# Where the weights of a 14-matrix layer and its experts are cast: GpSimd and SBUF, or one DMA from DRAM to DRAM

## The chip, the cores and the metric

One Trainium2 chip, all 8 NeuronCores. Each core computes one of the 8 sequences on its own; nothing passes between cores. The metric is the device time in microseconds (us) of the slowest core.

## The reference, cut to what matters

x has 8 sequences of 4096 rows of 1024 values; the weights are float32.

```python
# layer part 1, gated recurrence, on xn = layernorm(x)
xp    = silu(xn @ W_in.T)
alpha = sigmoid(xp @ W_alpha.T + b_alpha)
beta  = sigmoid(xp @ W_beta.T + b_beta)
v     = tanh(xp @ W_v.T + b_v)
h_t   = alpha_t * h_{t-1} + beta_t * v_t          # scan over the 4096 rows
x     = x + (h * silu(h)) @ W_out.T
# layer part 2 on x0 = layernorm(x)
hn  = rmsnorm(x0)
q   = (hn @ Wq + bq)                              # 16 heads of 64
k,v = split((hn @ Wdown + bdown) @ Wup + bup)
att = softmax(q_row . k_row / 8)                  # over the 16 heads of the same row
x1  = x0 + (att @ v) @ Wo + bo
h2  = rmsnorm(x1)
gate = softmax(h2 @ Wg + bg)                      # 8 experts
out = x + x1 + sum_e gate_e * (h2 @ We[e])
```

## The kernel before, in words

A core goes through its 4096 rows in 8 tiles of 512 rows. The matmuls run in bfloat16, and the weights do not fit in SBUF, so they are streamed from DRAM for every tile as *units* of 128x4096 bfloat16 (1.05 MB): 14 *main* units (W_in 0 and 1; alpha, beta and v 2 to 7; W_out 8 and 9; Wq 10 and 11; Wo 12 and 13) and 16 *expert* units. In the host's array `wall` they are float32, 2.1 MB each. The bfloat16 copies are made on the chip, during the first two tiles, and kept in the DRAM array `wscr`.

A tile's stages on TensorE (PE) are: t1 (transposes, L423), W_in (L442), the gates alpha, beta and v (L457, 24 chunks of 8 matmuls), W_out (L471), transposes (L484), Wdown (L492), Wq (L503) with Wup (L519), attention in 16 turns (`score` L532, transposes L555 and L558, products L568), Wo (L585), transposes (L599), gating (L606), and then t1 of the next tile. The experts of tile t-1 are computed as filler inside tile t: `ec(t, n)` on PE does n of the 64 blocks of 8 matmuls (L402), four blocks for each expert unit, and DVE adds each block to the output (L756). Tile 0 has no such filler. After tile 7 all 64 blocks of its experts run alone.

Each engine has one program in a fixed order, written out by hand, and waits on semaphores:

- **SP** issues the loads of x, the loads of main units `load_m` (L175, three buffers `wm`) and of expert units `load_e` (L187, two buffers `we`) from `wscr`, and the stores of the output.
- **POOL** (GpSimd) does the casting. `ld` fetches half a main unit in float32 (1.05 MB) into one of five staging places (two in xs, one in h2T, two in we). `cm(u)` (L304) casts both halves into `wm`, from where PE uses them in tile 0, and stores the unit to `wscr` (L313). It may overwrite a buffer only when PE is through with unit u-3. `lq` fetches a quarter of an expert unit into staging, and `eq` (L323) casts one, with a store (L325) and the next fetch (L285). In between POOL has two jobs for the compute: `rec(t, mc)`, which turns tanh into the sigmoid alpha (L334, 0.5 a + 0.5) before DVE's scan (L830) and copies the last column of h into `hcar` behind it (L336); and `pnorm(t, j)`, which scales the softmax in the attention's turn j (L340).
- **ACT** has the activations (tanh L659 to L665, silu L669, exp L711), and **DVE** the rest: L823 and the scan L830, the product L818, the softmax maximum L880, the copies out of PSUM L906 and L917.

The order on POOL is: the loads and casts of units 0 to 13, with `rec(0, ..)` among them; 4 quarters after unit 10 and 4 after unit 12; unit 13; then one quarter in each of tile 0's 16 attention turns; 24 quarters in one run; `rec(1, 0..7)`; and the last 16 quarters in tile 1's attention turns.

## Time and profile before

| what | value |
|---|---|
| three runs | 2191.55, 2195.59, 2197.11 us (median 2195.59) |
| the profiled execution, its own time | 2188.92 us |
| its span, slowest core (6) | 2187.3 us; the other cores 2165.8 to 2183.3 |
| TensorE clock granted, mean | 0.952 of 2.4 GHz |
| busy: PE, DVE, ACT, POOL | 89%, 55%, 33%, 19% |
| DMA | 367.86 MB, 168 GB/s over the span |

The profiled execution lies 6.7 us under the median of the three runs. Busy shares are means over a first sixth of the program, in which weights are cast, and the rest, in which they are only streamed; the views by stretch keep these apart. Times in the rows count from the start of the span. On core 6 the stage W_in begins at 43.1 us in tile 0, at 323.9 in tile 1, at 615.8 in tile 2, at 857.9 in tile 3 and at 1099.3 in tile 4.

### The profile page before, as it was taken

The numbers are of one execution on the slowest core, as the hardware profiler recorded it, in microseconds if no ns is written. First come the engines' busy times: TensorE is split into PE (matmuls) and PEld (weight loads), VectorE is DVE, ScalarE is ACT, GpSimd is POOL, SyncE is SP. The second block draws the span as 40 slices with busy tenths as digits, with TensorE's granted clock in tenths as the row PEclk, the third lists the DMA queues.
The fourth block names the chain that finished last, engine by engine and source line by source line (L and its number), as shares of the span: only waits on it lengthen the run. The fifth ranks groups of instructions, "written<-read, shape, count | busy, mean of one in ns | idle before, by whom it ended". The sixth has DMA issues, their size and how long they took to land.

```text
span 2187.3 us, 33374 instructions; the slowest of 8 cores (2165.8 to 2187.3 us)
## 1 busy us (share of the span) xinstructions
PE 1949.6 (89%) x11303; PEld 916.3 (42%) x11520; DVE 1195.9 (55%) x1991; ACT 714.3 (33%) x1841; POOL 417.8 (19%) x529
## 2 busy tenths in 40 slices
PE   2853466798999999999999999999999999999899
PEld 1321232344444444444444444444444444444444
DVE  3343440576446764577546854577537754576444
ACT  2223331352333533344233423353243433342200
POOL 4545654215200110102010110102010200111000
PEclk9976568899999999999999999999999999999999
DMA  9999899449554235433363336343453334423344
GB/s 285 271 263 255 214 218 257 154 146 238 189 201 170 102 127 173 178 135 116 141 206 135 119 114 218 136 148 116 157 190 135 120 132 173 154 97 117 116 154 154
DMA packets 62890, 367.86 MB, mean 168 GB/s; under 512 B 7731, under 2 KB 7859, under 8 KB 28406
## 3 DMA queue, kind: packets, MB, share of 16 engines
q1 hardware_dynamic: 41974, 270.92, 35.8%
q0 software_dynamic: 20752, 94.79, 16.2%
q8 instruction: 98, 1.61, 0.3%
q14 instruction: 66, 0.54, 0.1%
HBM read 317.86 MB, written 48.23 MB: 167 GB/s over the span
## 4 chain that ended last, share of the span: by engine, by line
PE 76%; DMA 13%; POOL 6%; issue 3%; DVE 1%; ACT 0%; DVEq 0%; SPq 0%; POOLq 0%; ACTq 0%
PE bank L402 36%; PE bank L457 13%; DMA wscr<-cvo 7%; PE bank L503 5%; PE bank L442 4%; PE bank L471 4%; PE bank L585 4%; DMA we<-wscr 2%; POOL cvo L323 2%; DMA h2T<-wall 2%; POOL wm L304 2%; PE bank L558 1%; PE bank L532 1%; PE bank L519 1%; PE bank L568 1%
## 5 line engine op out<-in xcount | busy, mean ns | idle before, releaser
L402 PE MATMUL bank<-we,h2T 128*128 128x512 bf16 x3954 | 922.8, 381 | 20.7 <-DVE gat L958 6.5
L756 DVE SCALAR_TENSOR_TENSOR xs<-bank,gat,xs 128x512 f32<-128x512 f32 x512 | 383.9, 750 | 447.5 <-PE bank L402 436.2
L402 PEld LDWEIGHTS bank<-we,h2T 128*128 128x128 bf16 x4096 | 387.7, 98 | 441.8 <-issue 29.1
L457 PE MATMUL bank<-F,wm 128*128 128x512 bf16 x1504 | 337.9, 384 | 47.5 <-ACT R L659 35.5
L340 POOL TENSOR_TENSOR pb<-pb,sml 128x512 bf16<-128x512 bf16 x128 | 133.3, 1042 | 727.4 <-DVE sml L888 726.9
L711 ACT ACTIVATE pb<-bank,sml 128x128 bf16<-128x128 f32 x512 | 180.7, 366 | 264.0 <-DVE sml L880 264.0
L457 PEld LDWEIGHTS bank<-F,wm 128*128 128x128 bf16 x1536 | 151.3, 99 | 233.0 <-issue 56.6
L823 DVE SCALAR_TENSOR_TENSOR R<-R 128x512 f32<-128x512 f32 x64 | 46.5, 727 | 181.1 <-ACT R L665 181.1
L471 PE MATMUL bank<-wm,F 128*128 128x512 bf16 x503 | 113.5, 384 | 18.2 <-POOL wm L304 17.7
L503 PE MATMUL bank<-F,wm 128*128 128x512 bf16 x503 | 122.1, 383 | 7.2 <-POOL wm L304 6.8
L334 POOL TENSOR_SCALAR R<-R 128x512 f32<-128x512 f32 x64 | 39.6, 619 | 463.7 <-ACT R L659 463.6
L830 DVE TENSOR_TENSOR_SCAN R<-R,hcar 128x512 f32<-128x512 f32 x64 | 82.2, 1284 | 73.7 <-POOL R L334 68.3
L585 PE MATMUL bank<-wm,F 128*128 128x512 bf16 x496 | 120.6, 383 | 1.9 <-DVE F L917 1.1
L867 DVE TENSOR_SCALAR kt<-bank,cphs 64x512 bf16<-64x512 f32 x128 | 89.6, 738 | 42.5 <-PE bank L519 42.3
L442 PE MATMUL bank<-F,wm 128*128 128x512 bf16 x503 | 111.4, 379 | 0.8
L723 ACT ACTIVATE tm<-R,sml 128x1024 bf16<-128x1024 f32 x32 | 36.7, 1148 | 223.2 <-DVE R L923 223.2
L711 ACT ACTIVATION_READ_ACCUMULATOR pb<-bank,sml 128x1 f32 x512 | 104.4, 204 | 0.0
L659 ACT ACTIVATE R<-bank,cpfs 128x512 f32<-128x512 f32 x64 | 44.0, 687 | 175.0 <-DVE F L818 132.4
L906 DVE COPY ptv<-bank 128x768 bf16<-128x768 bf16 x128 | 68.5, 535 | 59.6 <-PE bank L558 58.6
L694 ACT ACTIVATE qt<-bank,cphs 64x512 bf16<-64x512 f32 x128 | 87.5, 684 | 41.2 <-PE bank L503 38.7
L923 DVE SCALAR_TENSOR_TENSOR R<-xs,sml,bank 128x512 f32<-128x512 f32 x64 | 47.8, 748 | 80.0 <-PE bank L589 80.0
L555 PE MATMUL bank<-idbs,R 64*128 64x64 bf16 x512 | 38.0, 197 | 59.9 <-POOL pb L340 59.9
(97 smaller groups left out, 1843.1 us busy)
## 6 DMA issues: line engine op xcount, KB each, us to landing
we<-wscr SPq DMA_DIRECT2D x128, 1024.0 KB, 4.9
wm<-wscr SPq DMA_DIRECT2D x98, 1024.0 KB, 5.7
we<-wall POOLq DMA_DIRECT2D x16, 1024.0 KB, 10.3
xs<-wall POOLq DMA_DIRECT2D x32, 512.0 KB, 7.5
h2T<-wall POOLq DMA_DIRECT2D x32, 512.0 KB, 7.9
wscr<-cvo POOLq DMA_DIRECT2D x64, 256.0 KB, 6.2
out<-xs SPq DMA_DIRECT2D x32, 512.0 KB, 4.2
wscr<-wm POOLq DMA_DIRECT2D x14, 1024.0 KB, 14.1
```

Of the source, the lines that this page charges most:

```text
L340: gp.tensor_tensor(pb[j % 3][:, :].rearrange("p (g n) -> p g n", n=128), pb[j % 3][:, :].rearrange("p (g n) -> p g n", n=128), sml[:, RS + ...
L402: mm = pe.matmul(b[:, :], hT[:, kc * 512 + tb * 128:kc * 512 + (tb + 1) * 128], we[ui % NE][:, kc * 512:(kc + 1) * 512], start=(kc == 0), ...
L442: mm = pe.matmul(bk[4 + mc % 2][:, :], w[:, (mc % 4) * 1024 + kc * 128:(mc % 4) * 1024 + (kc + 1) * 128], F1[:, kc * 512:(kc + 1) * 512], ...
L457: mm = pe.matmul(bk[(mc % 2) * 3 + j][:, :], w[:, (ci % 4) * 1024 + kc * 128:(ci % 4) * 1024 + (kc + 1) * 128], F2[:, kc * 512:(kc + 1) * ...
L471: mm = pe.matmul(bk[u % 4][:, :], F1[:, kc * 512 + tb * 128:kc * 512 + (tb + 1) * 128], (w1 if half else w0)[:, kc * 512:(kc + 1) * 512], ...
L503: mm = pe.matmul(bk[mc % 2][:, :], w[:, (mc % 4) * 1024 + kc * 128:(mc % 4) * 1024 + (kc + 1) * 128], F2[:, kc * 512:(kc + 1) * 512], star ...
L585: pe.matmul(bk[u % 4][:, :], F1[:, kc * 512 + tb * 128:kc * 512 + (tb + 1) * 128], (w1 if half else w0)[:, kc * 512:(kc + 1) * 512], start ...
L694: r = s.activation(out=qv[:, :, off:off + 8], in_=bk[mc % 2][64 * hl:64 * hl + 64, :].rearrange("p (g i) -> p g i", i=8), func=AF.Identity ...
L711: r = s.activation(out=pb[j % 3][:, g * 128:(g + 1) * 128], in_=bk[j % 2][:, g * 128:(g + 1) * 128], func=AF.Exp, bias=sml[:, MX + (j % 3) ...
L756: v.scalar_tensor_tensor(dst, bk[6 + k % 2][:, :], gat[(t - 1) % 2][:, tb * 8 + e:tb * 8 + e + 1], dst, OP.mult, OP.add).then_inc(v_ec, 1)
L830: v.tensor_tensor_scan(hb[mc % 2], ta[mc % 2], tb_[mc % 2], hcar[:, mc:mc + 1], OP.mult, OP.add).then_inc(v_sc, 1)
L867: v.tensor_scalar_add(kv[:, :, hd * 8:hd * 8 + 8], b[0:64, :].rearrange("p (g i) -> p g i", i=8), cph[:, 16 + hd:17 + hd]).then_inc(v_k, 1)
```

## The change

- The experts are no longer cast by POOL. `ce(e)` is a single DMA that POOL issues, from `wall` (float32, DRAM) to `wscr` (bfloat16, DRAM), one for each of the 16 units. SP's `load_e` waits for that unit's own semaphore.
- These 16 are issued at fixed places: 0 before main unit 13 and 1 behind it; 2 to 5 in tile 0's attention turns 1, 5, 9 and 13; 6 when tile 0's Wo is done; 7 to 11 when PE is at given places of tile 1 (W_in, gates twice, W_out, Wq); 12 to 15 in tile 1's attention turns 2, 6, 10 and 14.
- POOL casts main units alone, always through the five staging places.
- 0.5 a + 0.5 moves from POOL to DVE, ahead of L823. The copy into `hcar` moves from POOL to ACT, ahead of the silu. The waits on POOL for both are gone.
- SP fetches the small constants ahead of x. POOL issues one half load, and the next four only when the third of x's four blocks has landed. x of tile 2 is fetched at the start of tile 1.

```diff
@@ sp_prog
+        sync.dma_start(out=cpf[:, :], in_=cpf_d).then_inc(s_c1, 16)
+        sync.dma_start(out=cph[:, :], in_=cph_d).then_inc(s_c1, 16)
+        sync.dma_start(out=idb[:, :], in_=idb_d).then_inc(s_c1, 16)
         for b in range(NB):
             sync.dma_start(out=xs[0][:, b * D:(b + 1) * D],
                            in_=xin[b * 128:(b + 1) * 128, :]).then_inc(s_xb[b], 16)
-        sync.dma_start(out=cpf[:, :], in_=cpf_d).then_inc(s_c1, 16)
...
             if idx < NEU:
-                sync.wait_ge(s_wq[0], 32 * (idx + 1))
-                sync.wait_ge(s_wq[1], 32 * (idx + 1))
+                sync.wait_ge(s_ce[idx], 16)
...
             if t == 2:
-                sync.wait_ge(c_ce, 48)
+                sync.wait_ge(c_cm, 2 * NMU)
...
-            if 3 <= t + 1 < NT:
+            if 2 <= t + 1 < NT:
                 load_x(t + 1)
@@ pool_prog
+        def ce(e):
+            u = NMU + e
+            gp.dma_start(out=wscr[u * 128:(u + 1) * 128, :],
+                         in_=wall_d[u * 128:(u + 1) * 128, :]).then_inc(s_ce[e], 16)
...
-        for h in range(5):
-            ld(h)
+        ld(0)
         gp.memset(R3[0:96, 0:1024], 0.0)
         gp.memset(one3[:, :], 1.0)
         gp.memset(bo3[:, :], 0.0)
         gp.memset(hcar[:, :], 0.0).then_inc(g_set, 1)
-        for u in range(3):
-            cm(u)
-        for u in range(3, 10):
+        gp.wait_ge(s_xb[2], 16)
+        for h in range(1, 5):
+            ld(h)
+        for u in range(13):
             cm(u)
...
-            for mc in ((0,), (1,), (2, 3), (4,), (5, 6), (7,), ())[u - 3]:
-                rec(0, mc)
-        cm(10)
-        eq(4)
-        cm(11)
-        cm(12)
-        eq(4)
+        ce(0)
         cm(13)
+        ce(1)
         for j in range(16):
             pnorm(0, j)
-            eq(1)
-        eq(24)
-        for t in range(1, NT):
-            for mc in range(NCH):
-                rec(t, mc)
+            if j % 4 == 1:
+                ce(2 + j // 4)
+        gp.wait_ge(p_wo, 8)
+        ce(6)
+        gp.wait_ge(p_win, 8 + 2)
+        ce(7)
+        gp.wait_ge(p_abv, 24 + 4)
+        ce(8)
+        gp.wait_ge(p_abv, 24 + 16)
+        ce(9)
+        gp.wait_ge(p_wout, 8 + 2)
+        ce(10)
+        gp.wait_ge(p_wq, 8 + 4)
+        ce(11)
+        for j in range(16):
+            pnorm(1, j)
+            if j % 4 == 2:
+                ce(12 + j // 4)
+        for t in range(2, NT):
             for j in range(16):
                 pnorm(t, j)
@@ act_prog
                 if mc >= 1:
                     s.wait_ge(v_sc, t * 8 + mc)
+                    s.activation(out=hcar[:, mc - 1:mc], in_=hb[(mc - 1) % 2][:, 511:512], func=AF.Copy)
@@ dve_prog
             for mc in range(NCH):
+                v.wait_ge(a_abv, t * 24 + mc * 3 + 1)
+                v.tensor_scalar(ta[mc % 2], ta[mc % 2], 0.5, 0.5, OP.mult, OP.add)
                 v.wait_ge(a_abv, t * 24 + mc * 3 + 3)
                 v.scalar_tensor_tensor(tb_[mc % 2], tb_[mc % 2], 1.0, tv[mc % 2], OP.add, OP.mult)
...
-                v.wait_ge(g_al, t * 8 + mc + 1)
-                if t > 0 or mc >= 2:
-                    v.wait_ge(g_hc, t * 8 + mc - 1 if mc >= 2 else t * 8)
```

What the two programs have on POOL, from unit 12 to the first turn of tile 0's attention. Before (L304 casts main halves, L323 expert quarters, L340 is `pnorm`; in brackets the semaphores waited for):

```order
L304 CAST wm<-we 128x2048 [waits p_wout,s_cv9,s_ld3]
L279 DMA we<-wall 128x2048 [waits c_cm]
L304 CAST wm<-we 128x2048 [waits s_ld4]
L279 DMA we<-wall 128x2048 [waits c_cm]
L313 DMA wscr<-wm 128x4096
L323 CAST cvo<-h2T 128x1024 [waits s_lq4,s_wq0]
L325 DMA wscr<-cvo 128x1024 [waits c_ce]
L285 DMA h2T<-wall 128x1024
...
L304 CAST wm<-we 128x2048 [waits p_wq,s_cv10,s_ld3]
L304 CAST wm<-we 128x2048 [waits c_cm,s_ld4]
L313 DMA wscr<-wm 128x4096 [waits c_cm]
L340 TENSOR_TENSOR pb<-pb,sml 128x512 [waits v_rs]
```

The same place in the changed program (L278 is the cast, L282 the store, L286 is `ce`, L291 is `pnorm`):

```order
L278 CAST wm<-we 128x2048 [waits p_wout,s_cv9,s_ld4]
L278 CAST wm<-xs 128x2048 [waits c_cm,s_ld0]
L282 DMA wscr<-wm 128x4096 [waits c_cm]
L286 DMA wscr<-wall 32x16384
L278 CAST wm<-xs 128x2048 [waits p_wq,s_cv10,s_ld1]
L278 CAST wm<-h2T 128x2048 [waits c_cm,s_ld2]
L282 DMA wscr<-wm 128x4096 [waits c_cm]
L286 DMA wscr<-wall 32x16384
L291 TENSOR_TENSOR pb<-pb,sml 128x512 [waits v_rs] x2
```

Four quarters with their semaphores s_lq and s_wq are gone from between units 12 and 13, and an instruction that waits for nothing stands there; it is built as 32 rows of 16384 elements.

On DVE, one column chunk of the gate stage in tile 0. Before (L823 beta times v, L830 the scan, L818 the product):

```order
L823 SCALAR_TENSOR_TENSOR R<-R 128x512 [waits a_abv]
L830 SCALAR_TENSOR_TENSOR R<-R,hcar 128x512 [waits g_al,g_hc]
L818 TENSOR_TENSOR F<-R 128x512 [waits a_sh]
```

In the changed program (L779 is the moved scaling, L781, L785 and L774 are the three above):

```order
L779 TENSOR_SCALAR R<-R 128x512 [waits a_abv]
L781 SCALAR_TENSOR_TENSOR R<-R 128x512 [waits a_abv]
L785 SCALAR_TENSOR_TENSOR R<-R,hcar 128x512
L774 TENSOR_TENSOR F<-R 128x512 [waits a_sh]
```

The scan has lost its two waits for POOL, and DVE has one instruction more in each chunk.

## Rows read from the trace of the kernel before

**Rows 1.** Busy time by stretch (us: busy and instructions of each engine, TensorE clock, DMA)
```profile
0.00:43.10 43.10, 3.36 (x32) 3.39 (x33) 7.50 (x18) 7.70 (x8) 21.19 (x28) 1.00 0.93 285
43.10:131.20 88.10, 59.85 (x253) 25.61 (x256) 37.53 (x39) 25.60 (x41) 48.87 (x55) 0.87 0.96 269
131.20:193.40 62.20, 42.91 (x192) 18.61 (x196) 33.81 (x56) 23.82 (x45) 28.42 (x33) 0.83 0.95 268
193.40:218.50 25.10, 0.01 (x1) 0.04 (x2) 0.84 (x2) 2.14 (x12) 11.17 (x14) 0.50 0.92 239
218.50:288.70 70.20, 28.37 (x309) 19.02 (x311) 31.99 (x72) 24.28 (x110) 49.81 (x64) 0.50 0.90 212
288.70:323.90 35.20, 25.24 (x167) 14.84 (x169) 12.70 (x22) 12.62 (x23) 15.07 (x22) 0.75 0.96 231
323.90:361.80 37.90, 37.74 (x172) 16.98 (x174) 9.33 (x11) 8.90 (x14) 18.70 (x26) 1.00 0.93 251
361.80:397.30 35.50, 0.00 (x0) 0.01 (x1) 3.74 (x4) 1.45 (x3) 17.92 (x26) 0.54 0.67 206
397.30:615.80 218.50, 207.05 (x1239) 96.23 (x1265) 134.12 (x233) 78.46 (x214) 56.58 (x74) 0.97 0.62 186
...
857.90:1099.30 241.40, 239.28 (x1416) 112.40 (x1443) 146.99 (x249) 89.24 (x230) 25.16 (x32) 1.00 0.42 149
```

**Rows 2.** Waits, PE, first 460 us (us in total, times, longest)
```profile
PE bank L555 <- POOL pb L340: 50.1, 16, 25.1
...
PE bank L457 <- ACT R L659: 35.5, 1, 35.5
```

**Rows 3.** Timeline, PE (start, length, instructions, idle before and its releaser)
```profile
131.25 16.16 PE L471 MATMUL bank<-wm,F 128*128 128x512 bf16 x62 [17.73 <-POOL wm L304]
...
177.43 3.17 PE L503 MATMUL bank<-F,wm 128*128 128x512 bf16 x8 [6.78 <-POOL wm L304]
...
590.71 12.25 PE L402 MATMUL bank<-we,h2T 128*128 128x512 bf16 x55
```

**Rows 4.** Timeline, POOL, `pnorm` in two turns of the first tile's attention
```profile
240.06 1.05 POOL L340 TENSOR_TENSOR pb<-pb,sml 128x512 bf16<-128x512 bf16 x1
...
243.78 1.05 POOL L340 TENSOR_TENSOR pb<-pb,sml 128x512 bf16<-128x512 bf16 x1
```

**Rows 5.** Timeline, one turn of the same attention on PE and DVE
```profile
241.56 0.61 PE L558 MATMUL bank<-idbs,pb 128*128 128x128 bf16 x4
...
242.34 0.56 DVE L906 COPY ptv<-bank 128x768 bf16<-128x768 bf16 x1 [1.05 <-PE bank L558]
...
243.15 0.42 PE L568 MATMUL bank<-ptv 128*64 128x64 bf16 x8 [0.98 <-DVE ptv L906]
...
243.51 0.61 PE L532 MATMUL bank<-kt,qt 72*128 72x128 bf16 x4
```

**Rows 6.** Timeline, POOL: two DMAs that cast, issued behind each other
```profile
73.69 0.55 POOL L358 DMA_DIRECT2D wdnb<-wdn  x1
74.21 0.56 POOL L359 DMA_DIRECT2D wupb<-wup  x1
```

**Rows 7.** DMA issues (KB each, median us from issue to landing)
```profile
wm<-wscr SPq DMA_DIRECT2D x98, 1024.0 KB, 5.7
...
wupb<-wup POOLq DMA_DIRECT2D x1, 256.0 KB, 13.9
...
wdnb<-wdn POOLq DMA_DIRECT2D x1, 128.0 KB, 12.9
```

**Rows 8.** Timeline, DVE and PE, end of the gate stage of a late tile
```profile
911.53 0.69 DVE L823 SCALAR_TENSOR_TENSOR R<-R 128x512 f32<-128x512 f32 x1 [2.55 <-ACT R L665]
...
920.96 0.68 DVE L818 TENSOR_TENSOR F<-R 128x512 bf16<-128x512 f32 x1
...
922.92 12.25 PE L471 MATMUL bank<-wm,F 128*128 128x512 bf16 x55
```

**Rows 9.** DVE line 823 in the first 460 us: ns min/median/max
```profile
L823 DVE SCALAR_TENSOR_TENSOR R<-R x16: 666/693/2930, 64.4 to 421.8; 128x512 f32<-128x512 f32 x16
```

More of the change, by code:

```diff
@@ L104, in build_program @@
     gat = [sb(f"gat{i}", [128, 32], F32) for i in range(2)]
-    cvo = [sb(f"cvo{i}", [128, 1024], BF16) for i in range(2)]
-    h1f = h2T[1][:, :].bitcast(F32)
-    stgh = [xs[2][:, 0:2048], xs[2][:, 2048:4096], h1f, we[0][:, :].bitcast(F32), we[1][:, :].bitcast(F32)]
-    stgq = [xs[2][:, i * 1024:(i + 1) * 1024] for i in range(4)] + [h1f[:, 0:1024], h1f[:, 1024:2048]]
+    stgh = [xs[2][:, 0:2048], xs[2][:, 2048:4096]] + [t[:, :].bitcast(F32) for t in (h2T[1], we[0], we[1])]
     vt = R3[:, :].bitcast(BF16)
@@ L131, in build_program @@
     s_ld = [sem(f"s_ld{i}") for i in range(5)]
-    s_lq = [sem(f"s_lq{i}") for i in range(6)]
-    s_wq = [sem(f"s_wq{i}") for i in range(2)]
-    c_cm, c_ce = sem("c_cm"), sem("c_ce")
+    s_ce = [sem(f"s_ce{i}") for i in range(NEU)]
+    c_cm = sem("c_cm")
     s_x = [sem(f"s_x{i}") for i in range(3)]
@@ L158, in sp_prog @@
                            in_=xin[b * 128:(b + 1) * 128, :]).then_inc(s_xb[b], 16)
-        sync.dma_start(out=cpf[:, :], in_=cpf_d).then_inc(s_c1, 16)
-        sync.dma_start(out=cph[:, :], in_=cph_d).then_inc(s_c1, 16)
-        sync.dma_start(out=idb[:, :], in_=idb_d).then_inc(s_c1, 16)
         sync.wait_ge(g_set, 1)
@@ L236, in sp_prog @@
                 load_m(m0 + 5 + i)
-            if t == 1:
-                load_x(2)
             ec(t, A_ABV)
@@ L264, in pool_prog @@
     def pool_prog(gp):
-        def hslot(h):
-            return h % 5 if h < 20 else 3 + h % 2
-        def hcount(h):
-            return sum(1 for i in range(h + 1) if hslot(i) == hslot(h))
-        def qslot(q):
-            return q % 6 if q < 48 else 4 + q % 2
-        def qcount(q):
-            return sum(1 for i in range(q + 1) if qslot(i) == qslot(q))
         def ld(h):
             u, hf = h // 2, h % 2
-            gp.dma_start(out=stgh[hslot(h)],
-                         in_=wall_d[u * 128:(u + 1) * 128, hf * 2048:(hf + 1) * 2048]
-                         ).then_inc(s_ld[hslot(h)], 16)
-        def lq(q):
-            u, qq = NMU + q // 4, q % 4
-            gp.dma_start(out=stgq[qslot(q)],
-                         in_=wall_d[u * 128:(u + 1) * 128, qq * 1024:(qq + 1) * 1024]
-                         ).then_inc(s_lq[qslot(q)], 16)
+            gp.dma_start(out=stgh[h % 5],
+                         in_=wall_d[u * 128:(u + 1) * 128, hf * 2048:(hf + 1) * 2048]).then_inc(s_ld[h % 5], 16)
         def cm(u):
@@ L302, in cm @@
                 h = 2 * u + hf
[L303 to L304 removed]
+                gp.wait_ge(s_ld[h % 5], 16 * (h // 5 + 1))
+                gp.tensor_copy(wm[u % NM][:, hf * 2048:(hf + 1) * 2048], stgh[h % 5]).then_inc(c_cm, 1)
                 gp.wait_ge(c_cm, h + 1)
[L306 removed]
+                if h + 5 < 2 * NMU:
                     ld(h + 5)
[L308 to L336 removed]
+            gp.dma_start(out=wscr[u * 128:(u + 1) * 128, :], in_=wm[u % NM][:, :]).then_inc(s_cv[u], 16)
+        def ce(e):
+            u = NMU + e
+            gp.dma_start(out=wscr[u * 128:(u + 1) * 128, :],
+                         in_=wall_d[u * 128:(u + 1) * 128, :]).then_inc(s_ce[e], 16)
         def pnorm(t, j):
@@ L698, in act_prog @@
                 hd = 2 * mc
-                if mc == 0:
-                    s.wait_ge(g_hc, t * 8 + 8)
                 s.wait_ge(p_wup, t * 16 + hd + 1)
@@ L932, in dve_prog @@
                     v.wait_ge(p_t3, t * 4 + kc // 2 + 1)
-                if t == 1 and kc == 0:
-                    v.wait_ge(c_ce, 64)
                 bb = bkb[(4, 5, 0, 1)[kc // 2]]
```

36 lines of the change are left out of this document (1 added, 35 removed).

## The prediction

> **What bounds the kernel now.** I read the busy times by stretch first, then PE's waits, then PE's timeline at each long wait, and last POOL's timeline to see what it did meanwhile.
>
> In a late tile PE is busy for 239.3 of 241.4 us at full clock, with DVE at 147 and POOL at 25 [rows 1]. Six of the eight tiles, and the last experts, are bound by PE, and no engine but PE could shorten them. What can be won lies before 615.8 us. Tile 0 takes 280.8 us (43.1 to 323.9), tile 1 takes 291.9, against 241.4 for a late one.
>
> In tile 0 up to 193 us DMA is 95% busy at 268 GB/s or so [rows 1], and PE waits for cast weights: 17.7 us before W_out, which needs unit 9, and 6.8 us in Wq, which needs unit 11 [rows 3]. Then PE stands for 25.1 us in front of the attention's first transposes; it waits for `pnorm` on POOL [rows 1, 2], which stands in POOL's program behind eight expert quarters and unit 13. In the attention POOL adds a quarter's cast and two DMA issues to each turn: `pnorm` comes every 3.72 us [rows 4], the clock is at 0.50, which is 1.2 GHz, and the stage lasts 70.2 us [rows 1]. All 16 turns together hold PE for 50.1 us, the 25.1 among them [rows 2]. In tile 1 PE stands for 35.5 us for a tanh on ACT [rows 2]; that one waits for DVE's scan and the scan for `rec(1, 0)`, which is queued behind the run of 24 quarters. PE does nothing from 361.8 to 397.3 us while POOL is busy [rows 1].
>
> **The change part by part.** The sum is made against the profiled execution, 2188.9 us.
>
> *Until W_out of tile 0.* Half a unit in float32 is 1.05 MB, a stored unit too. Up to 131.2 us the core moved 285 x 43.1 + 269 x 88.1 = 36.0 MB [rows 1]. What unit 9 needs is x (2.1 MB), 20 halves (21.0), nine stores (9.4) and 0.7 of small things: 33.2 MB. The rest was quarters and halves fetched ahead. At the same rate that moves unit 9 from 131.2 to 121 us: -10. Bounds: 0, if stores or casts set the pace, and -15, if POOL, which no longer stops for `rec`, keeps DMA at the 285 GB/s of the first stretch. That x and the constants come first has x there at 11 us (3.1 MB with one half unit, at 285 GB/s), and W_in could begin some 20 us sooner than at 43.1, but that gives nothing by itself: it is hidden by the wait for units, which only grows by it. If the units were all there, up to 10 us more would show.
>
> *Unit 11* is no longer behind four quarters: -7 (bounds 0 and -7).
>
> *The 25.1 us.* `pnorm(0, 0)` now waits only for unit 13 ahead of it, and for two DMA issues. All main units, with x of tile 1 and 11 stores, are 2.1 + 29.4 + 2.1 + 11.5 + 0.7 = 45.8 MB, at 268 GB/s 171 us, and its casts end near 174. PE's own work, moved by 17, is ready for `pnorm` at 176. So -25, with -15 as the other end, if unit 13 comes 10 us late. With these three the attention begins near 176, not 218: -42.
>
> *The attention of tile 0.* POOL has 1.05 us per turn left. What then limits a turn is PE's loop with DVE's copy in it: from the transposes' start at 241.56 to the scores' end at 244.12 it is 2.56 us, with DVE's copy (0.56) in between [rows 5], and some 0.3 for the narrower transposes of V ahead of them (half of 0.61, an estimate): 2.9 us. 16 turns and 2 us at the ends are 49 us instead of 70.2: -21. Bounds -13 (turns of 3.4 us, if DMA issues get in the way) and -27 (2.5 us, if the clock rises). The 35.2 us from Wo to tile 1 [rows 1] stay; the last product, square sums and norms are a chain on ACT and DVE that the change does not touch.
>
> *The stop in tile 1* goes with `rec`: -35.5. What is late next is the main units' loads; see the rivals.
>
> *The rest of tile 1* is 291.9 - 35.5 = 256.4 us, 15 more than a late tile. Its attention had quarters on POOL; I keep 3 us for late loads: -12 (bounds -15 and +20).
>
> *The work that moves to DVE and ACT.* No row shows 0.5 a + 0.5 on DVE. It reads one float32 tile: nearest above is L823 with two inputs, 0.69 us [rows 8], below is nothing. In a late tile DVE is idle for 2.55 us ahead of L823 in each chunk [rows 8], and tanh of alpha is ready in that time, so I take 0. At the end of the stage the last product ends at 921.6 us, and W_out starts at 922.9 [rows 8]; 1.3 us are left, while the small copy on ACT costs some tenths before the last silu. DVE does an expert block right ahead of that product in any case. Both 0, up to 0.69 x 64 = 44 us as the far end.
>
> In tile 0 DVE's scaling runs beside POOL's casts. Next to them L823 has once taken 2.93 us instead of 0.69 [rows 9]. The Trainium skill says (SBUF — State Buffer, Who interferes with whom) that a DVE instruction in a two-port mode and GpSimd exclude each other for a whole instruction, and that `tensor_scalar` can take such a mode. By it each of 8 scalings could stand behind a cast; the row agrees that something of the kind happens. By the row at most 8 x 2.2 = 18 us are at stake, all of it while PE waits for unit 9 anyway, so the sum stays.
>
> *The 16 DMAs that cast.* No row shows one from DRAM to DRAM. Two DMAs that cast into SBUF stand behind each other: issued at 73.7 and 74.2 [rows 6], landed after 12.9 and 13.9 us [rows 7], the second 1.5 us after the first. Its source has 0.52 MB, a quarter of a unit. As a rate that makes 6 us per unit; if its whole 13.9 us were its own, 56 us. Between them lies what a unit moves in all, 3.15 MB at 269 GB/s: 12 us. I take 12, as casting was no burden in the queue there. POOL pays 0.55 us for the issue [rows 6], 16 times, beside other work. At 12 us, paced some 20 us apart in tile 1, they fit: unit 15 is issued last, and PE wants its load near 487 us (four blocks behind Wo in tile 1, now at 598 [rows 3], less 111).
>
> *Sum:* -42 - 21 - 35.5 - 12 = -110.5, so 2078.4 us for the profiled execution. The median of the runs shown lies 6.7 higher than the profiled time; the forecast for it is 2195.6 - 110.5 = **2085**.
>
> **The rivals.** A measurement of this kernel tells 0.3% (7 us) from no change.
>
> 1. *Casts crowd out main units in tile 1.* A main unit lasts PE 32 x 12.25/55 = 7.1 us [rows 3]; with three buffers its load may take 14 us, and takes 5.7 [rows 7]. In the gate stage such loads ask for 150 GB/s, the casts for another 150, x of tile 2 comes on top, and the best stretch had 285 [rows 1]. For it: `ce` is built as 32 rows of 64 KB, two for each of 16 DMA engines, so a load can stand behind long pieces. Against: from 323.9 to 361.8 us quarters and main loads ran side by side at 251 GB/s, and PE was busy for 37.74 of 37.90 us [rows 1]. Price: nine casts hold up a load by 3 to 4 us each beyond what is spare, 30 us: about 2115. The Trainium skill says (DMA: Bandwidth & Descriptors, Queues, rings and completion order) that a DMA engine switches between queues only at packet boundaries, which speaks for this rival if a packet is as long as a row; no row here shows packet lengths of such a DMA.
> 2. *The casts are slow, and the kernel becomes slower.* Cast 0 is issued near 162 us, and unit 15 is wanted at 487: up to 20 us per unit cost nothing. From there each us costs 16. Break-even is (487 + 110 - 162)/16 = 27 us per unit, or 78 GB/s of source. At 40 us the last lands at 802, 315 us late: about 2400. For it: DRAM is both ends, and no row excludes it. Against: 1.5 us between the two landings.
> 3. *DVE becomes late in the gate stage of each tile:* +44 at the most, about 2129. Against it the 2.55 us of idle time.
> 4. *The units of tile 0 come faster still,* and its attention runs at a higher clock: the far ends of the first terms, -5 and -6, and up to 10 us as the earlier start shows: about 2065.
> 5. *The change does less than it says:* if expert casts take DMA time from the last main units, the 25.1 us wait is only half gone. That is within the forecast's range.
>
> **How the numbers follow.** The forecast, 2085 give or take 15: 0.58. Crowding: 0.17. Slow casts: 0.07, of which 0.05 ends slower and 0.01 within 0.3%. DVE: 0.03. Faster still: 0.15. The range reaches down to 2060, which takes in rival 4, and up to 2125, which takes in rival 1; outside lie slow casts, most of DVE's case, and the tails of the others. Faster 0.94, same 0.01, slower 0.05.
>
> **What would show it.** Attention's first transposes at 176 (165 to 190) us; `pnorm` every 2.9 us; tile 1's W_in near 261; no wait of PE over 5 us in tile 1's gate stage; tile 2 near 505; late tiles still 241.4 us. A DMA wscr<-wall landing in under 20 us. I am wrong about the casts if PE waits for we<-wscr or wm<-wscr in tile 1 for tens of us; about DMA as the pace of tile 0 if unit 9 is there much before 115 us or after 131; about DVE if a late tile lasts over 243 us.

## The result, and the profile after

| | before | after |
|---|---|---|
| runs, us | 2191.55, 2195.59, 2197.11 | 2072.49, 2073.36, 2274.20 |
| median, us | 2195.59 | 2073.36 |
| profiled execution: own time, span | 2188.92, 2187.3 | 2072.49, 2069.7 (core 2) |
| DMA traffic, MB | 367.86 | 334.25 |

The changed kernel takes 0.9445 of the time before (95% interval 0.9415 to 0.9475), 122 us less by the medians. The run of 2274.20 us is one of those in which a whole die runs at a lower clock; such runs are left out, here and in every time and ratio below. Measured once more on another chip, in six runs of 2066.50 to 2070.07 us, the ratio was 0.9459 (0.9434 to 0.9484).

First the page of the changed kernel: the span in 40 slices of 51.7 us.

```profile
PE   4666699999999999999999999999999999999899
...
POOL 5443100110002100020001100020000200011000
PEclk9876699999999999999999999999999999999999
DMA  8999875665533354334543354333543344433344
```

PE is well short of full only in the first five slices, and in them POOL is half busy at most, while DMA is at 80% or more. After slice 5 nothing is left to win from the casting.

Busy time by stretch, for the same stages as in [rows 1]: up to W_in, to the gates, to W_out, to the first attention transposes, tile 0's attention, from Wo to W_in of tile 1, tile 1, and the late tile 3.

```profile
0.00:27.84 27.84, 3.35 (x33) 3.38 (x34) 8.37 (x18) 7.70 (x8) 11.41 (x19) 1.00 0.75 216
27.84:42.65 14.81, 13.97 (x67) 6.20 (x65) 14.10 (x14) 4.78 (x8) 12.06 (x10) 1.00 1.03 337
42.65:122.84 80.19, 48.14 (x192) 19.79 (x193) 34.99 (x34) 22.12 (x41) 38.91 (x36) 0.83 0.98 299
122.84:177.71 54.87, 41.34 (x196) 18.12 (x197) 35.12 (x58) 24.48 (x48) 21.99 (x20) 0.87 0.92 275
177.71:224.23 46.52, 27.86 (x309) 18.76 (x309) 31.86 (x73) 25.77 (x118) 17.51 (x19) 0.50 1.06 147
224.23:258.55 34.32, 24.95 (x169) 14.15 (x169) 11.72 (x22) 11.98 (x23) 0.55 (x1) 0.80 0.66 166
258.55:501.07 242.52, 241.27 (x1443) 112.34 (x1442) 149.80 (x256) 90.71 (x239) 21.02 (x25) 1.00 0.63 177
743.04:984.53 241.49, 240.99 (x1444) 112.34 (x1443) 149.89 (x256) 90.06 (x238) 16.62 (x16) 1.00 0.42 149
```

Against [rows 1]: the attention of tile 0 starts at 177.7 us instead of 218.5 (-40.8) and takes 46.5 instead of 70.2 (-23.7). Tile 1 takes 242.5 instead of 291.9 (-49.4), about as much as a late tile, though the casts of nine expert units run beside it. The late tile is unchanged, and DVE's 149.9 us in it are 2.9 more than before. (Read off PE's timeline, the W_in stages of tiles 3 and 4 begin at 857.0 and 1097.9 us before, not at 857.9 and 1099.3 as given above, and at 743.0 and 984.1 after: a late tile takes 240.9 and 241.0 us.) Tile 2 starts at 501.1 instead of 615.8.

PE's timeline where it waits in tile 0 (start, length, instructions, idle before and its releaser; L414 are the gates, L428 W_out, L441 and L556 transposes).

```profile
64.63 9.09 PE L414 MATMUL bank<-F,wm 128*128 128x512 bf16 x32 [6.95 <-POOL wm L278]
...
122.84 15.90 PE L428 MATMUL bank<-wm,F 128*128 128x512 bf16 x64 [11.98 <-POOL wm L278]
147.45 3.47 PE L441 MATMUL bank<-idbs,tm 128*128 128x128 bf16 x32 [8.71 <-ACT tm L640]
...
250.35 3.23 PE L556 MATMUL bank<-idbs,tm 128*128 128x128 bf16 x32 [7.97 <-ACT tm L689]
```

The wait for unit 9 is 12.0 us here (17.7 in [rows 3]); that before Wq and the 25.1 us before the attention are gone. In the gates PE now waits for units in five places, 20.1 us in all, because it got there sooner: W_in began at 27.8 us, not 43.1. What is left otherwise is a chain on ACT and DVE, the same as before.

The waits of PE from the end of tile 0's attention to 780 us (us in total, times, longest) are these and two more of under 0.8 us:

```profile
PE bank L556 <- ACT tm L689: 8.0, 1, 8.0
PE bank L563 <- DVE h2T L887: 1.4, 1, 1.4
PE bank L359 <- DVE xs L712: 1.2, 3, 0.9
PE bank L359 <- DMA we<-wscr: 0.7, 1, 0.7
...
```

In tile 1 nothing waits for a main unit, and 0.7 us is all that PE waits for the casts there. The casts themselves, from POOL's line that issues them (ns of an issue, first and last start, then issue to landing):

```profile
L286 POOL DMA_DIRECT2D wscr<-wall x16: 491/542/551, 156.7 to 446.1; - x16
...
DMA to landing us min/median/max: 8.8/13.0/34.6
```

The six issued up to the end of tile 0's attention took 22.3 to 34.6 us to land, the ten behind them 8.8 to 14.6.

### The profile page after: what moved, and what is told of

The parts are those of the page before. It is cut to its first block, busy times and chain, and to the rows that moved or that the text cites. A ratio compares the mean times of both kernels' runs of the same rounds, so it can differ in the third digit from the quotient of the medians.

```text
span 2069.7 us, 33009 instructions; the slowest of 8 cores (2058.9 to 2069.7 us)
## 1 busy us (share of the span) xinstructions
PE 1954.5 (94%) x11520; PEld 914.0 (44%) x11520; DVE 1229.8 (59%) x2055; ACT 721.7 (35%) x1905; POOL 223.2 (11%) x225
## 2 busy tenths in 40 slices
DMA packets 49317, 334.25 MB, mean 161 GB/s; under 512 B 5939, under 2 KB 6067, under 8 KB 14326
## 3 DMA queue, kind: packets, MB, share of 16 engines
q0 software_dynamic: 7184, 61.23, 12.3%
## 4 chain that ended last, share of the span: by engine, by line
PE 89%; DMA 5%; DVE 2%; issue 2%; POOL 1%; ACT 1%; DVEq 0%; SPq 0%; ACTq 0%; POOLq 0%
PE bank L359 41%; PE bank L414 14%; PE bank L460 6%; PE bank L542 5%; PE bank L428 5%; PE bank L399 5%; DMA we<-wall 2%; PE bank L489 2%; PE bank L515 2%; PE bank L525 2%; PE bank L476 2%; DMA wscr<-wm 1%; PE bank L512 1%; PE bank L441 1%; PE bank L449 1%
## 5 line engine op out<-in xcount | busy, mean ns | idle before, releaser
L359 PE MATMUL bank<-we,h2T 128*128 128x512 bf16 x4096 | 938.1, 379 | 9.9 <-DVE gat L909 6.5
L414 PE MATMUL bank<-F,wm 128*128 128x512 bf16 x1536 | 339.4, 383 | 20.9 <-POOL wm L278 20.1
L291 POOL TENSOR_TENSOR pb<-pb,sml 128x512 bf16<-128x512 bf16 x128 | 132.9, 1039 | 1440.9 <-DVE sml L841 1440.9
L414 PEld LDWEIGHTS bank<-F,wm 128*128 128x128 bf16 x1536 | 151.4, 99 | 207.8 <-issue 31.4
L428 PE MATMUL bank<-wm,F 128*128 128x512 bf16 x512 | 113.7, 384 | 12.0 <-POOL wm L278 12.0
L781 DVE SCALAR_TENSOR_TENSOR R<-R 128x512 f32<-128x512 f32 x64 | 49.5, 774 | 122.6 <-ACT R L622 122.6
L833 DVE TENSOR_REDUCE sml<-bank 128x4 f32<-128x512 f32 x128 | 87.2, 682 | 3.1 <-PE bank L489 1.7
L785 DVE TENSOR_TENSOR_SCAN R<-R,hcar 128x512 f32<-128x512 f32 x64 | 83.6, 1307 | 5.2 <-issue 0.4
L428 PEld LDWEIGHTS bank<-wm,F 128*128 128x128 bf16 x512 | 50.5, 99 | 74.1 <-issue 14.9
L542 PEld LDWEIGHTS bank<-wm,F 128*128 128x128 bf16 x512 | 50.3, 98 | 63.1 <-issue 3.8
## 6 DMA issues: line engine op xcount, KB each, us to landing
xs<-x SPq DMA_DIRECT2D x7, 2048.0 KB, 10.8
```

Source lines behind the costliest of these rows:

```text
L291: gp.tensor_tensor(pb[j % 3][:, :].rearrange("p (g n) -> p g n", n=128), pb[j % 3][:, :].rearrange("p (g n) -> p g n", n=128), sml[:, RS + ...
L359: mm = pe.matmul(b[:, :], hT[:, kc * 512 + tb * 128:kc * 512 + (tb + 1) * 128], we[ui % NE][:, kc * 512:(kc + 1) * 512], start=(kc == 0), ...
L414: mm = pe.matmul(bk[(mc % 2) * 3 + j][:, :], w[:, (ci % 4) * 1024 + kc * 128:(ci % 4) * 1024 + (kc + 1) * 128], F2[:, kc * 512:(kc + 1) * ...
L428: mm = pe.matmul(bk[u % 4][:, :], F1[:, kc * 512 + tb * 128:kc * 512 + (tb + 1) * 128], (w1 if half else w0)[:, kc * 512:(kc + 1) * 512], ...
L542: pe.matmul(bk[u % 4][:, :], F1[:, kc * 512 + tb * 128:kc * 512 + (tb + 1) * 128], (w1 if half else w0)[:, kc * 512:(kc + 1) * 512], start ...
L833: v.tensor_reduce(sml[:, MX + (j % 3) * 4:MX + (j % 3) * 4 + 4], bk[j % 2][:, :].rearrange("p (g n) -> p g n", n=128), axis=AX, op=OP.max, ...
```

## The experiments

Twelve runs on four chips; the kernel before ran beside each, and its medians there were 2181.7 to 2186.4 us. So the ratios compare across chips, the times only within one. e5_twice, e6_pieces and e8_unpaced_pieces rest on one run each, without an interval. e3_rec_alone is an edit of the kernel before; the others start from the changed one, and after_again is that one itself.

**e1_order: the first 50 us as they were.** x goes ahead of the constants, and five half units are fetched at once.

```diff
+        for h in range(5):
+            ld(h)
-        ld(0)
         gp.memset(R3[0:96, 0:1024], 0.0)
...
-        gp.wait_ge(s_xb[2], 16)
-        for h in range(1, 5):
-            ld(h)
```

> The changed kernel with its start put back: x ahead of the constants, and five half loads issued at once. Theory (bytes set the pace of tile 0, and the early start is hidden): W_in begins near 43 us instead of 28, W_out of tile 0 at 121 to 125 us as in the changed kernel (122.8), total 2073 to 2079 us. Rival (the start is part of the gain that the sum left out): W_out near 133 us, total 2083 or more.

Measured: 2067.70 us in the middle of four runs, ratio 0.9505 (0.9433 to 0.9578), which cannot be told from the changed kernel. PE's timeline:

```profile
38.71 3.46 PE L378 MATMUL bank<-idbs,tm 128*128 128x128 bf16 x32 [38.71 <-ACT tm L590]
112.19 13.10 PE L426 MATMUL bank<-wm,F 128*128 128x512 bf16 x49 [13.48 <-DVE F L772]
```

The first transposes come 14 us later than in the changed kernel, and W_out 10.6 us sooner, which neither the theory nor the rival had. No unit is waited for in the gates: the loads had no pause, while in the changed kernel POOL issues no further half unit until x's third block is there, at 15.6 us, and DMA is only 75% busy up to 27.8 us. So that part of the change gives nothing here. What PE waits for last before W_out is DVE, but by little: DVE's last product ends at 112.05 us, and POOL's cast of the second half of unit 9 at 111.51. This is POOL's timeline and then DVE's:

```profile
109.25 2.26 POOL L278 CAST wm<-we 128x2048 bf16<-128x2048 f32 x1
```

```profile
110.09 1.96 DVE L772 TENSOR_TENSOR F<-R 128x512 bf16<-128x512 f32 x1 [0.34 <-ACT R L625]
```

Had DVE been free, W_out could have begun half a microsecond earlier. DVE is slowed all the same. Its timeline in the gate stage:

```profile
59.66 2.20 DVE L777 TENSOR_SCALAR R<-R 128x512 f32<-128x512 f32 x1 [3.61 <-ACT R L614]
...
76.97 2.31 DVE L772 TENSOR_TENSOR F<-R 128x512 bf16<-128x512 f32 x1
80.17 0.43 DVE L777 TENSOR_SCALAR R<-R 128x512 f32<-128x512 f32 x1 [0.89 <-ACT R L614]
```

The scaling (L777) takes 2.20 or 0.43 us, the product (L772) 2.31 or 0.67. The long ones are longer by 1.6 to 1.8 us, nearly a cast of POOL (1.9 us). By the Trainium skill (SBUF — State Buffer, Who interferes with whom) a DVE instruction in a two-port mode and GpSimd exclude each other for a whole instruction, and one with two inputs in SBUF contends with a GpSimd instruction that reads SBUF. The scaling's lengths agree with the first, the product's with the second.

**e2_rec_pool: the scaling and the carry copy back on POOL.** All the rest of the change stays, the casts as single DMAs too; `rec(1, ..)` is spread between their issues.

```diff
-                v.tensor_scalar(ta[mc % 2], ta[mc % 2], 0.5, 0.5, OP.mult, OP.add)
...
+                v.wait_ge(g_al, t * 8 + mc + 1)
...
+            gp.tensor_scalar(ta[mc % 2], ta[mc % 2], 0.5, 0.5, OP.mult, OP.add).then_inc(g_al, 1)
```

> The changed kernel with the gate scaling and the carry copy back on GpSimd, between its casts, and the expert casts still by DMA. Theory (the scaling and the copy matter only where quarters are queued ahead of them): no stop in tile 1, late tiles 241.5 us, and tile 0's W_out at most 8 us later (131 instead of 123), since POOL now stops for the scan between casts; total 2073 to 2082 us. Rival (the move off GpSimd is itself a large part): W_out at 131 and a gap in tile 1's gate stage of 10 us or more, total above 2090.

Measured: 2072.07, 2079.51 and 2091.93 us, ratio 0.9531 (0.9483 to 0.9580). W_out starts at 121.97 us, and in tile 1 PE waits for no `rec`, as the theory had it. So with the casts off POOL, POOL could do both jobs at a cost between 0.3% (the fastest run against that of e1_order, 2066.03 us, on the same chip) and 0.9% (by the ratios). Whether that cost is real stays open: the interval lies just above that of the first measurement (0.9415 to 0.9475) and overlaps those of after_again and e1_order.

**e3_rec_alone: only this part of the change, in the kernel before.**

```diff
-        def rec(t, mc):
...
+                v.tensor_scalar(ta[mc % 2], ta[mc % 2], 0.5, 0.5, OP.mult, OP.add)
...
+                    s.activation(out=hcar[:, mc - 1:mc], in_=hb[(mc - 1) % 2][:, 511:512], func=AF.Copy)
```

> The kernel before with only the scaling moved to DVE and the carry copy to ACT; expert quarters are still cast on GpSimd. Theory: the 35.5 us stop at tile 1's first scan goes, unit 9 comes some us earlier, and the 25 us in front of the attention and its 70 us stay; the quarters are done at the same time as before, so an expert load can become late instead: total 2195 less 30 to 45, 2150 to 2165. Rival (the quarters are needed at that time anyway): PE waits for expert loads in tile 1 for most of the 35 us, total above 2180.

Measured: 2149.64 us, ratio 0.9825 (0.9804 to 0.9846). PE's waits in the first 600 us:

```profile
PE bank L545 <- POOL pb L334: 54.8, 21, 25.4
...
PE bank L493 <- POOL wm L304: 13.1, 1, 13.1
PE bank L392 <- DMA we<-wscr: 13.0, 2, 11.3
PE bank L461 <- POOL wm L304: 11.2, 1, 11.2
```

The stop of 35.5 us is gone, and a wait of 11.3 us for an expert unit stands in its place: PE now gets there before POOL's run of 24 quarters has brought that unit. The 25 us before the attention stay. The theory holds: 34 us less than the kernel before took on this chip. Of the whole gain of 5.5% this part alone brings 1.75, and all the rest without it (e2_rec_pool) 4.7. They overlap, since either one removes the stop.

**e4_unpaced: all expert casts in one run ahead of the attention.**

```diff
+        for e in range(2, NEU):
+            ce(e)
-            if j % 4 == 1:
-                ce(2 + j // 4)
...
```

> The changed kernel with casts 2 to 15 issued in one run, before the first softmax scaling of tile 0. Theory (a cast takes 6 to 12 us of the DMA engines, and nothing waits for it until tile 1): all 16 are done by 173 + 14 x 9 = 300 us; loads of main units for tile 1 stand behind them, and PE waits in W_in or the gate stage of tile 1 for 0 to 15 us; total 2073 to 2090. Rival (crowding as in rival 1): main loads take over 14 us each while the casts run, PE waits 30 us or more, total above 2100.

Measured: 2140.85 us, ratio 0.9802 (0.9784 to 0.9820). PE's waits up to 560 us, the busy time in the two stretches of the backlog, the issue line of the casts, and the landing of main units issued between 163 and 300 us:

```profile
PE bank L381 <- DMA wm<-wscr: 38.5, 1, 38.5
PE bank L396 <- DMA wm<-wscr: 27.2, 2, 20.5
```

```profile
163.00:300.00 137.00, 64.18 (x520) 37.80 (x521) 51.52 (x106) 43.58 (x161) 21.91 (x27) 0.61 1.00 137
300.00:340.00 40.00, 18.26 (x74) 7.47 (x71) 3.97 (x6) 5.14 (x8) 0.00 (x0) 0.74 0.95 171
```

```profile
L286 POOL DMA_DIRECT2D wscr<-wall x16: 498/498/516, 147.8 to 167.8; - x16
...
DMA to landing us min/median/max: 28.5/98.8/169.6
```

```profile
DMA to landing us min/median/max: 63.9/86.7/94.4
```

The last cast lands at 167.8 + 169.6 = 337.4 us: 16 casts in 189.6 us of a full DMA, 11.9 us each with what ran beside them. A main unit, which lands in 6.0 us in the median of the program, took 63.9, 86.7 and 94.4 in this stretch, and that costs 65.7 us of waits: the rival came about. It is not a wait for the whole backlog: the load issued at 162.3 us landed after 38.5 us, with most of the casts still to come. If the queues take turns by row, a load of 8 rows for each of 16 DMA engines stands behind 8 rows of casts; a cast has 2 such rows, 6 us each, so that makes 48 us (an estimate from the 11.9 us) for one load alone, and more for loads that stand behind each other. So the pacing is worth about 3.6%, by the ratios.

**e8_unpaced_pieces: the same, each cast in four DMAs of 128x1024.**

```diff
-            gp.dma_start(out=wscr[u * 128:(u + 1) * 128, :],
-                         in_=wall_d[u * 128:(u + 1) * 128, :]).then_inc(s_ce[e], 16)
+            for q in range(4):
+                gp.dma_start(out=wscr[u * 128:(u + 1) * 128, q * 1024:(q + 1) * 1024],
+                             in_=wall_d[u * 128:(u + 1) * 128, q * 1024:(q + 1) * 1024]).then_inc(s_ce[e], 16)
```

> The unpaced kernel with each cast as four DMAs of 128 rows x 1024 elements. Theory (the queues take turns by row, so that a row of 8 KB of a main load stood behind one of 64 KB of a cast): with rows of 4 KB a main load gets its turn twenty times as often, lands in under 20 us instead of 87, PE's waits for wm<-wscr in tile 1 shrink from 66 us to under 15, total 2070 to 2090. Rival (it is the amount of data in flight, not the length of rows): waits of 40 us or more stay, total above 2110.

Measured: one run, 2104.77 us, 36 less than e4_unpaced (on another chip, where the kernel before took 1.9 us more). PE's waits up to 560 us, and the landing of the main units issued between 163 and 300 us:

```profile
PE bank L495 <- POOL pb L292: 23.8, 2, 23.5
...
PE bank L342 <- DMA we<-wscr: 10.1, 1, 10.1
```

```profile
DMA to landing us min/median/max: 12.2/14.1/17.1
```

The bytes are the same and the casts are queued at the same place in the program, but in shorter rows and four DMAs each, and a main unit lands in 14.1 us instead of 86.7; PE waits for none in tile 1. That is the theory against its rival; the total is above its 2070 to 2090. What is left is the other price of a run of issues: 60 of them stand between unit 13 and the first `pnorm` on POOL, and PE waits 23.5 us for that, and 10.1 for an expert unit. The one long DMA has 32 rows of 64 KB of source, the four have rows of 4 KB: by the profile's page, POOL's queue moves its 61.23 MB in 7184 packets in e4_unpaced and in 15632 here. The 8448 more are 64 x 128 rows for 16 x 32, and 768 under 512 bytes, so what the profile counts as a packet is one row. By the Trainium skill (DMA: Bandwidth & Descriptors, Queues, rings and completion order) a DMA engine turns from one queue to another at packet boundaries. The pair of runs agrees in that shorter rows make shorter turns; how many rows go in one turn no run shows.

**e6_pieces: the changed kernel's pacing, with the four pieces.** The edit is that of e8_unpaced_pieces alone.

> The changed kernel, paced as it is, with each cast as four DMAs of 128 rows x 1024 elements (4 KB of source per row) in place of one that runs as 32 rows of 16384 (64 KB of source). Theory (the pacing already keeps the long rows out of the way): total within 6 us of 2073; loads we<-wscr and wm<-wscr land sooner beside the casts (the two of tile 0's attention in under 20 us instead of 38), and the casts themselves later. Rival (short rows cost the DMA engines much more): casts land 30 us or more after issue in tile 1, and PE waits there.

Measured: one run, 2075.47 us, within the theory's 6 us of 2073, and two waits for expert units, 3.3 us in all. The two expert loads of tile 0's attention landed after 13.5 and 15.2 us (39.4 for the one issued at 185.7 us in the changed kernel), so long rows stand in the way of a load there too; but PE waits for neither. Where the casts are paced, their rows made no difference to the time.

**e5_twice: every expert cast done twice**, the first time into an array that nothing reads.

```diff
+            gp.dma_start(out=wscr2[e * 128:(e + 1) * 128, :],
+                         in_=wall_d[u * 128:(u + 1) * 128, :]).then_inc(s_cx, 16)
```

> The changed kernel with every expert cast issued twice, the first time into an array that nobody reads; the output is the same. Theory (a cast costs 11 to 12 us of the DMA engines when they are full, 6 otherwise, and up to 20 us per unit are free): the pairs take 12 us of the 20 that the places in tile 1 leave, but 20 to 23 us each in tile 0's attention, so a backlog stands at the start of tile 1 and main loads wait behind it there; total 2073 plus 5 to 40 us. Rival (the casts are nearly free): 2073 to 2078. Rival (DMA is already at its limit in tile 1): 80 us or more.

Measured: one run, 2226.54 us, slower than the kernel before (2185.21). PE's waits up to 560 us:

```profile
PE bank L419 <- DMA wm<-wscr: 50.9, 2, 31.9
PE bank L404 <- DMA wm<-wscr: 36.0, 1, 36.0
...
PE bank L364 <- DMA we<-wscr: 25.1, 3, 10.0
...
PE bank L433 <- DMA wm<-wscr: 8.5, 1, 8.5
```

It took some 150 us more than the changed kernel, where the theory had 5 to 40: that is the size of the second rival (80 or more). But DMA is full only up to 320 us, and at 0.72 from there to tile 2, so it is the backlog of the theory, only much larger. Had a cast cost twice as much, the change would have lost. Of these 120.5 us, 95.4 are waits for main units, not for the expert units that are late. For those PE waits 25.1 us here and 53.5 over the whole program, so that all waits for loads come to 148.9 us. Up to tile 2 (655.2 us) DMA has a busy share of 0.85, 557 us of work, against 391 in the changed kernel: by that a cast takes 10.4 us of it.

**e7_direct: main units cast by DMA as well.** POOL casts nothing. Each of the 14 is loaded as a whole from float32 DRAM into bfloat16, in one of eight buffers (`wm`, `we`, h2T, halves of xs[2]), from where PE uses it and POOL stores it.

```diff
-                gp.tensor_copy(wm[u % NM][:, hf * 2048:(hf + 1) * 2048], stgh[h % 5]).then_inc(c_cm, 1)
...
+        def ld(u):
+            gp.dma_start(out=ub0[slot[u]], in_=wall_d[u * 128:(u + 1) * 128, :]).then_inc(s_ld[u], 16)
...
+        for u in range(8):
+            ld(u)
```

> A new version: the 14 main units are cast on the way in as well, by one DMA each from DRAM into eight bfloat16 buffers that are free in tile 0 (wm, we, h2T[1], both halves of xs[2]), so that all loads can run ahead of the stores; GpSimd casts nothing. Theory (tile 0 waits for bytes, and 14.7 MB of them are stores that nobody needs yet): units 0 to 7 are there at (2.1 + 16.8) MB / 300 GB/s = 65 us, PE waits for no unit in the gate stage, DVE no longer stands behind casts, W_out near 90 to 95 instead of 123, total 2040 to 2050. Rival (a cast on the way into SBUF is slower than a plain load): units come every 10 us or more, W_out at 120 or later, total 2070 or more.

Measured: 2072.94 to 2077.55 us, ratio 0.9496 (0.9479 to 0.9513), no better than the changed kernel; the theory had 2040 to 2050. PE's timeline:

```profile
55.25 3.18 PE L383 MATMUL bank<-idbs,tm 128*128 128x128 bf16 x32 [55.25 <-ACT tm L595]
119.37 5.90 PE L431 MATMUL bank<-wm,F 128*128 128x512 bf16 x18 [4.69 <-DVE F L777]
```

From W_in (58.3 us) to W_out are 61 us instead of 95, without one wait for a unit. But x, issued at 2.7 us beside eight casting loads, had PE start 31 us later than in the changed kernel. The next run shows that it was these loads that held x up. That it was by their rows of 16 KB, as in e4_unpaced, is likely and not shown: no run shortened these rows.

**e10_direct_xfirst: x first here too.** POOL issues nothing until x's second quarter has landed, and five of the loads wait for the third.

```diff
+        gp.wait_ge(s_xb[1], 16)
+        ld(0)
         gp.wait_ge(s_xb[2], 16)
-        for u in range(8):
+        for u in range(1, 6):
             ld(u)
```

> e7_direct again, but POOL issues no unit's load before x has landed: the first unit waits for x's second quarter and the next five for the third. Theory (in e7 the units were in time and only x was starved behind the long rows of the casting loads): x lands by 15 us, W_in of tile 0 starts near 24 to 28, W_out 61 to 70 us behind it at 88 to 98 instead of 119 to 123, and the whole comes 20 to 30 us under the changed kernel, 2040 to 2053 us. Rival (units become the bound again as soon as PE starts early, since the same 46 MB have to be moved at about 300 GB/s): W_out stays near 110 to 120, PE waits for units in the gates, and the time is 2065 to 2075. Second rival: stores and expert casts collect behind each other and tile 1 waits for its main loads by more than 10 us.

Measured: 2068.36 us, ratio 0.9469 (0.9428 to 0.9509), which cannot be told from the changed kernel. W_out starts at 91.96 us, as the theory had it, 31 us before the changed kernel's; tile 1's W_in is 22.7 us ahead of it (235.9 for 258.6), and tile 2 only 6.0 (495.1 for 501.1). Tile 1 gives most of it back:

```profile
259.40 8.70 PE L411 MATMUL bank<-F,wm 128*128 128x512 bf16 x32 [14.94 <-DMA wm<-wscr]
```

This is the second rival, and the total of the theory, 2040 to 2053, did not come.

**e11_direct_later: the casts spread later.** Three in tile 0's attention instead of four, one more in that of tile 1.

```diff
-            if j % 4 == 1:
-                ce(2 + j // 4)
+            if j in (6, 10, 14):
+                ce(2 + (j - 6) // 4)
```

> e10_direct_xfirst with the expert casts spread later (casts 2 to 4 at turns 6, 10 and 14 of tile 0's attention, the fifth behind Wo, five in tile 1 before its attention, five in that attention). If the casts and stores crowd tile 1's main loads in e10, waits of PE in tile 1 shrink here and the time is below e10's by their sum; if they don't, the two are within 0.3 percent, or this one is slower by waits for expert weights in tile 1's attention.

Measured: 2057.69 and 2065.23 us, ratio 0.9439 (0.9394 to 0.9485), whose interval overlaps e10's. The wait in tile 1 is 12.7 us instead of 14.9, so spreading the casts did little about it. The load was issued at 209.4 us, and PE went on at 247.6. Four casts were under way in that time: those of 176.2, 188.7, 211.7 and 231.9 us landed at 213.6, 223.5, 233.2 and 247.6.

**e12_direct_pieces: the same with the four pieces**, one in a turn of tile 0's attention from turn 4 on.

```diff
+            if j >= 4:
+                cq(1)
...
+                gp.dma_start(out=wscr[u * 128:(u + 1) * 128, q * 1024:(q + 1) * 1024],
+                             in_=wall_d[u * 128:(u + 1) * 128, q * 1024:(q + 1) * 1024]).then_inc(s_ce[e], 16)
```

> e11_direct_later with each expert cast cut in four DMAs of 128 x 1024 (source rows of 4 KB instead of 64 KB), one piece per turn in tile 0's attention. In e11 the second W_in unit of tile 1 was issued at 209 us and landed near 247, and PE stood 12.7 us for it. Theory (it stood behind long rows of the casts; a queue is passed over for a whole row): that wait falls under 3 us, tile 2 begins near 475 us instead of 486, and the span is 2041 to 2048 us, some 10 below e11 and 20 to 28 below the changed kernel on this chip. Rival (the DMA engines simply have too much to move up to 247 us: 46 MB of main units and six expert units in 190 us): the wait stays within 3 us of 12.7, or moves to the expert units, and the span stays near 2056.

Measured: 2059.18 us in the middle of six runs (2057.16 to 2067.78), ratio 0.9425 (0.9394 to 0.9457). The wait of 12.7 us for a main unit is gone (the two loads issued there landed after 12.9 and 17.8 us, in e11_direct_later after 37.9 and 38.8), but four for expert units took its place, 11.5 us in all. PE's timeline (L373 are the experts):

```profile
323.83 3.57 PE L373 MATMUL bank<-we,h2T 128*128 128x512 bf16 x8 [4.48 <-DMA we<-wscr]
...
381.58 3.57 PE L373 MATMUL bank<-we,h2T 128*128 128x512 bf16 x8 [4.82 <-DMA we<-wscr]
```

Tile 2 starts at 487.5 us, in e11_direct_later at 486.1. How much DMA had to do until then, from the busy time up to the start of tile 2, for the kernel before, the changed one, e11_direct_later and e12_direct_pieces:

```profile
0.00:615.80 615.80, 404.54 (x2360) 194.73 (x2401) 271.56 (x455) 184.96 (x468) 267.72 (x337) 0.84 0.81 226
```

```profile
0.00:501.07 501.07, 400.88 (x2401) 192.74 (x2402) 285.96 (x471) 187.54 (x484) 123.45 (x129) 0.90 0.78 211
```

```profile
0.00:486.05 486.05, 399.45 (x2400) 193.19 (x2401) 269.86 (x471) 187.44 (x484) 60.64 (x87) 0.90 0.84 187
```

```profile
0.00:487.45 487.45, 403.30 (x2400) 195.12 (x2401) 269.81 (x471) 187.47 (x484) 85.81 (x135) 0.90 0.90 186
```

Span times DMA share: 499 us of work before, 391 after, 408 and 439 in the last two. So half of theory and half of rival hold: the wait for the main unit went, and waits for expert units came. DMA worked 31 us more, 1.9 us for each expert unit. That is not the price of short rows in every kernel: by the same sum it is 22 us between e6_pieces (413 us) and the changed kernel, and 2 between e8_unpaced_pieces (421) and e4_unpaced (419). The shares of the cores of one execution differ by up to 0.03, some 15 us. Nor are the rows all that the edit changes: it spreads the pieces over more turns as well.

**after_again: the changed kernel on that chip.**

> The changed kernel itself, on the same chip as e12_direct_pieces, so that the two can be compared without the difference between chips. Expected 0.9445 of the kernel before, as measured before, with e12_direct_pieces 0.010 to 0.014 below it. Rival: the two are within 0.3 percent of each other.

Measured: 2068.00 us, ratio 0.9459. e12_direct_pieces is 8.8 us faster, 0.43%, between the rival's 0.3% and the 1.0 to 1.4% that were expected; five of its six runs lie below the fastest of the changed kernel. That is the best version of this study, and less than a third of what its 28.5 us earlier start of tile 1 promised (227.4 us against 255.9).

## Why the prediction was right

The sum said -110.5 us for the profiled execution, and it was 2188.92 - 2072.49 = 116.4; for the median 2085 was forecast, and 2073.36 came, inside the range and near its lower end. Half of these 11.6 us is no step of the sum: it took the median to lie 6.7 us above the profiled execution, as before, and it lay 0.9 above. Step by step:

- **Until W_out of tile 0**, -10: it started at 122.8 us instead of 131.2, -8.4. That this is close is in part luck, because two sizes were wrong against each other. I had the constants and x first at no price, and they leave DMA a quarter idle in the first 28 us; and I had 285 GB/s as the far end, and DMA moved 305 from there to W_out. e1_order, without the idle quarter, had unit 9 at 111.5 us and W_out at 112.2, beyond my far end of -15, and before the 115 us by which I would be wrong about DMA as the pace.
- **Unit 11 and the 25.1 us**, -7 and -25: both waits are gone, and the attention began at 177.7, where I had 176.
- **The attention of tile 0**, -21: -23.7. A turn is 2.8 us (`pnorm` at 186.87, 189.69, 192.50), where I had 2.9; the clock stayed at 0.50.
- **The stop in tile 1 and the rest of it**, -35.5 and -12: together -49.4, 1.9 more than forecast. e3_rec_alone shows that the stop was the queue on POOL, and that the casts had to leave POOL as well.
- **The work moved to DVE and ACT**, 0: the late tile takes 241.0 us, before 240.9. The scaling takes 0.43 us, below my 0.69, and ahead of the next input DVE still waits for ACT. This is its timeline in tile 4:

```profile
1037.29 0.43 DVE L779 TENSOR_SCALAR R<-R 128x512 f32<-128x512 f32 x1 [0.89 <-ACT R L616]
1038.66 0.69 DVE L781 SCALAR_TENSOR_TENSOR R<-R 128x512 f32<-128x512 f32 x1 [0.94 <-ACT R L622]
```

- **The 16 casts**, 12 us each: 11.9 in e4_unpaced with the loads beside them, 10.4 by e5_twice. The size is right, the way to it is not shown: I divided bytes read and written, 3.15 MB, by a rate in which the rows count each byte once. In the profile's 61.23 MB of POOL's queue a cast stands with its 1.05 MB, and in e4_unpaced a full DMA moved 137 GB/s of that kind, not 269. Landing took 13.0 us in the median; the sign "under 20 us" failed for six, up to 34.6, for which nothing waited.
- **The rest.** By the spans the gain is 117.6 us. Of the 7.1 above the sum, 4.2 lie before tile 2 (501.1 us, where 615.8 - 110.5 = 505.3 was forecast), and 2.9 behind its start, 1568.6 us against 1571.5. No experiment looked there; the two spans are those of different cores, and the cores of one execution of the changed kernel differ by 10.8 us.

Of the rivals, the first, crowding, did not come about with this pacing: the main units issued between 160 and 420 us landed after 7.1 us in the median, at most 18.8 (before, between 40 and 400 us: 11.7 and 15.2), and PE waited for none. It is real all the same: without the pacing it cost 65.7 us, and e8_unpaced_pieces bears out the cause given, loads behind long rows. The second, slow casts, had the right sign and a price that was too low. I had 27 us per unit as break-even and 16 us for each us beyond 20, so 64 us at two casts of 12. e5_twice took some 150 us more than the changed kernel, and was slower than the one before. PE's waits for expert units are 53.5 us in it, near those 64, but 95.4 for main units come on top. The step that failed there is that only the late expert units would count: a backlog stops the main units first. The third, DVE late in every tile, did not come. In the casting phase e1_order has DVE slowed beside the casts, but there it is late by 0.5 us only, behind unit 9. The fourth, faster still, did not come either: unit 9 was no earlier than forecast (122.6 us, forecast 121), and the clock in the attention did not rise. The fifth did not: nothing is left of the 25.1 us.
